# VectorE adds the steps and makes tiles in both passes of a two-layer graph aggregation, and the setup normalises first and gathers 36 tiles

### What is the reference?

```python
h = maximum(layernorm(x), 0)
# two SAGE layers (first pass: 128 -> 256; second pass: 256 -> 128)
agg = segment_sum(h[src], dst, 12500) * inv_deg
h = relu(concat([h, agg], 1) @ W1 + b1)
agg = segment_sum(h[src], dst, 12500) * inv_deg
x = x + log_softmax(concat([h, agg], 1) @ W2 + b2)
# then layernorm, relu, a projection and two transformer convolutions
# over the same edges (4 heads), which the change does not touch
```

### What does the change do?

VectorE no longer copies finished blocks. TensorE writes each step's product by itself into one of eight places of PSUM (two groups of four), and VectorE adds it to the block's sums in SBUF, in the order of the steps; the sums are zeroed in groups of four blocks on the way. Between its adds VectorE makes columns of a tile, 16 per group, as ScalarE does in the second pass: 40 tiles of the first pass (from the ninth on) and 48 more of the second. For this the first pass loads its table into SBUF and turns it, four blocks per group from the fifth group on, and the own part of the hidden layer reads the turned table and no longer loads and turns its blocks. In the setup VectorE does the norm ahead of the step tables, GpSimd's three subtractions move to VectorE, two tiles' groups (8 gathers) are issued before the row gathers and seven (28) after them, into a ring that the first pass takes over. Several tables (banks, ends and beginnings of blocks) are no longer built or loaded.

The diff, cut to its core:

```diff
+AHEAD = 9
+FIRST_AHEAD = 2
+FIRST_MADE = 4 * SETS
+TURN_AT = 4
 setup_phase, gpsimd
+                for h in range(2):
+                    pool.wait_ge(norm.stored[h], 16 * (NG // 2))
+                for k in range(FIRST_AHEAD):
+                    gather(k)
                 pool.wait_ge(steps_ready, 1)
                 for n, (lo, hi) in enumerate(HALVES):
                     for j in range(lo, hi):
                         pool.indirect_dma_start(rec[:, j, :], None, edge_rows,
...
-                    pool.tensor_tensor(pen[:, lo:hi, 1:P], df[:, lo:hi, 1:P], df[:, lo:hi, 0:P - 1], ALU.subtract).then_inc(pen_step, 1)
...
+                for k in range(FIRST_AHEAD, AHEAD):
+                    gather(k)
 setup_phase, vector
+                for n in range(NG + 1):
+                    if n < NG:
+                        norm.front_vector(dve, n)
+                    if n > 0:
+                        norm.back_vector(dve, n - 1)
                 dve.wait_ge(last_in, 32)
...
+                places()
+                records(0)
+                penalties(0)
                 records(1)
 sage_edges
+        makers, since = (BY_VECTOR, FIRST_MADE) if keeps else (BY_BOTH, 0)
+        banks, turn_at = (1, TURN_AT) if keeps else (2, 0)
...
-        ps = psum("ps_sums", [P, SUM_BANKS * 512])
+        ps = psum("ps_sums", [P, 2 * GR, 256])
 sage_edges, gpsimd
-                    for k in range(RG):
+                    for k in range(begun if lap == 0 else 0, RG):
                         gather(lap, k)
 sage_edges, scalar, release
-                    top = act.value_load(newest[0:1, bass.ds(c * KG + k, 1)], min_val=1, max_val=NB)
...
-                    act.wait_ge(bank_free, top)
 sage_edges, vector
-                def flush(block, b):
...
+                def make(k, nodes, lo, hi):
+
+                    for i in range(lo, hi):
+                        tile, e = divmod(k * COLS + i, P)
+                        node = dve.snap(nodes[i], donate=True, min_val=0, max_val=N - 1)
+                        ins = dve.tensor_copy(msgT[:, makers.index(VECTOR), tile % 2, e:e + 1], t.qreg[:, bass.ds(node, 1)])
+                        if e == P - 1:
+                            ins.then_inc(cols_made[1], 1)
...
+                def group(n, at):
+
+                    zero(n)
+                    nodes = nodes_of(n + 2)
+                    dve.wait_ge(sums_ready, n + 1)
+                    before = None
+                    for i in range(GR):
+                        if i == 0 and n > 0:
+                            dve.wait_ge(added, n)
+                        if before is not None:
+                            chain.need(before)
+                        acc = t.acc[:, bass.ds(at[(n * GR + i) % (CH // 2)] * MW, MW)]
+                        ins = dve.tensor_tensor(acc, acc, ps[:, n % 2 * GR + i, 0:MW], ALU.add)
+                        if i < GR - 1:
+                            before = chain.mark(ins)
+                        else:
+                            ins.then_inc(added, 1)
+                        if nodes is not None:
+                            make(n + 2, nodes, COLS // GR * i, COLS // GR * i + COLS // GR)
+                    if keeps and 0 <= n - turn_at < TURNS:
+                        enter_blocks(n - turn_at)
+                    if n in last_cols:
+                        entered(last_cols[n])
...
 sage_edges, tensor, chunk_sums
                         pe.wait_ge(sel_ready, m + 1)
+                        if m >= 2:
+                            pe.wait_ge(added, m - 1)
                         for i in range(GR):
                             j = (k * GR + i) % (CH // 2)
-                            last = pe.matmul(ps[:, bass.ds(to[j] * 512, MW)], sel[:, h * CH + k * GR + i, :],
-                                             msg[:, bass.ds(at[j] * MW, MW)], start=False, stop=False, skip_group_check=True)
+                            last = pe.matmul(ps[:, m % 2 * GR + i, 0:MW], sel[:, h * CH + k * GR + i, :],
+                                             msg[:, bass.ds(at[j] * MW, MW)], start=True, stop=True)
```

More of the change, by code:

```diff
@@ L65 @@
 EARLY = 8
-SUM_BANKS = 4
+ZEROED = 4
 BEHIND = RG // 2
+AHEAD = 9
+FIRST_AHEAD = 2
 HELD = 16
@@ L83, with made_tile, maker_of, is_made @@
 LAST_MADE = (MADE - 1) // SETS * PERIOD + MADE_AT[(MADE - 1) % SETS]
-assert MADE * P % COLS == 0 and LAST_MADE < E // P
+assert MADE * P % COLS == 0 and LAST_MADE + VECTOR < E // P
 MAKING = MADE * P // COLS
[L88 to L99, removed]
+def made_tile(k, maker):
+    return k // SETS * PERIOD + MADE_AT[k % SETS] + maker
+def maker_of(tile, makers):
+    for maker in makers:
+        for q in range(SETS):
+            if (tile - maker - MADE_AT[q]) % PERIOD == 0:
+                return maker, q
+    return None
+def is_made(tile, makers, since):
+    at = maker_of(tile, makers)
+    return at is not None and made_tile(since, at[0]) <= tile <= LAST_MADE + at[0]
+def place_of(tile, makers):
+    at = maker_of(tile, makers)
+    if at is None:
+        return tile % RING
+    return RING + (MADE_PLACES if at[0] == SCALAR else 0) + at[1] + SETS * (tile // PERIOD % 2)
 LAST_COLS = {-(-P * (k + 1) // COLS) - 1: k for k in range(MADE)}
 TURN = 4
+LOAD_AT = 3
 TURNS = -(-NB // TURN)
-def last_use_of(made):
-    tile = made // SETS * PERIOD + MADE_AT[made % SETS]
+def last_use_of(tile):
     return min(tile + NB, STEPS - 1) // GR + 1
-def rows_landed(k, lap):
+def rows_landed(k, lap, makers, since):
     tiles = [(n * RG + k) * GR + i for n in range(lap + 1) for i in range(GR)]
-    return sum(not is_made(tile) for tile in tiles)
+    return sum(not is_made(tile, makers, since) for tile in tiles)
 assert NB % GB == 0 and NC_ % 2 == 0 and SJ * P == STEPS
@@ L224, in declare_sums, with declare_ring, setup_phase @@
     t.acc = ctx.enter_context(nc.sbuf_tensor("sums", [P, NB * AW], F32))
-def setup_phase(nc, t, x, edge_rows, last_dst):
+def declare_ring(nc, t, ctx):
+    t.ring = ctx.enter_context(nc.sbuf_tensor("ring", [P, (RING + MADE_PLACES) * MW], F32))
+    t.ring_src = ctx.enter_context(nc.sbuf_tensor("ring_src", [P, 2, SB], I32))
+    t.ring_src_in = [nc.alloc_semaphore(f"ring_src_in{b}") for b in range(2)]
+    t.ring_gathered = [nc.alloc_semaphore(f"ring_gathered{k}") for k in range(RG)]
+def setup_phase(nc, t, x, edge_rows, last_dst, src_cols):
     with room(nc, "setup") as (sb, psum, sem):
@@ L299, in _ @@
                 with nc.allow_non_contiguous_dma("small tables"):
+                    norm.sync(sp)
                     sp.dma_start(lastd[:, :], last_dst.partition_broadcast(P)).then_inc(last_in, 16)
                     sp.dma_start(lastr[:, :], last_dst.rearrange(by_row, p=P)).then_inc(last_in, 16)
-                    norm.sync(sp)
+                    for b in range(2):
+                        sp.dma_start(t.ring_src[:, b, :], src_cols[:, b * SB:b * SB + SB]).then_inc(t.ring_src_in[b], 16)
                     sp.wait_ge(rows_ready, 1)
-                    for table, rows_i in ((t.slot_d, slot), (t.need_d, need), (t.last_d, lastuse), (t.bank_d, bank), (t.top_d, begun_i),
+                    for table, rows_i in ((t.need_d, need), (t.last_d, lastuse),
                                           (t.b_d.rearrange("c b -> (c b)"), bi)):
@@ L338, in _, with gather @@
                     pool.memset(pen[:, :, lo:hi], 1.0).then_inc(pen_zero, 1)
+                def gather(k):
+                    for j in range(k * GR, k * GR + GR):
+                        to = place_of(j, BY_VECTOR)
+                        pool.indirect_dma_start(t.ring[:, to * MW:to * MW + D], None, t.h_d,
+                                                bass.IndirectOffsetOnAxis(ap=t.ring_src[:, 0, j:j + 1],
+                                                                          axis=0)).then_inc(t.ring_gathered[k], 16)
+                pool.wait_ge(t.ring_src_in[0], 16)
+                for h in range(2):
+                    pool.wait_ge(norm.stored[h], 16 * (NG // 2))
+                for k in range(FIRST_AHEAD):
+                    gather(k)
                 pool.wait_ge(steps_ready, 1)
@@ L359, in _, with records @@
                 link(dve.tensor_scalar(first[:, :], first[:, :], 0.0, None, ALU.max))
+                def records(n):
+                    lo, hi = HALVES[n]
+                    full = [P, hi - lo, P]
+                    of = slice(lo, hi)
+                    dve.wait_ge(rows_in[n], 16 * (hi - lo))
+                    link(dve.tensor_copy(df[:, of, :], rec[:, of, 0:P]))
+                    link(dve.tensor_tensor(rel[:, of, :], df[:, of, :], bc(b128[:, of], 2, full), ALU.subtract))
+                    link(dve.tensor_scalar(inblk[:, of, :], rel[:, of, :], 0.0, None, ALU.is_ge))
+                    link(dve.scalar_tensor_tensor(inblk[:, of, :], rel[:, of, :], P - 1.0, inblk[:, of, :],
+                                                  ALU.is_le, ALU.mult))
```

(156 more changed lines are left out.)

187 lines of the change are left out of this document (82 added, 105 removed).

### What does the profiler show before the change?

The page is one execution under the profiler, slowest core; times in us unless marked ns, Lnnn a source line. Parts: engine busy times, 40 slices in busy tenths (PEclk is TensorE's granted clock), DMA queues, the critical chain, the costliest instruction groups (busy, mean ns, idle before and its releaser), DMA issues. The chain is left out here.

```text
span 8775.3 us, 130707 instructions
## 1 busy us (share of the span) xinstructions
PE 5228.4 (60%) x25255; PEld 4456.6 (51%) x25255; DVE 3720.5 (42%) x10804; ACT 3208.8 (37%) x13039; POOL 6265.5 (71%) x6563
## 2 busy tenths in 40 slices
PE   2565555557555555554666666666676666666666
PEld 1554444445444444443555555555555555555553
DVE  4000000002000000002777777777787777777778
ACT  4555555554333333332422222222222222222222
POOL 4777777773777777776677777777557777777776
PEclk8667766778555555556877777777797777777777
DMA  5555555557444444444666767767636776676673
GB/s 177 177 171 178 176 176 178 174 172 233 129 122 122 122 122 122 122 121 145 204 217 216 222 214 219 219 213 224 190 132 217 220 219 217 216 222 217 216 224 104
DMA packets 748041, 1597.27 MB, mean 182 GB/s; under 512 B 194928, under 2 KB 402185, under 8 KB 727293
## 3 DMA queue, kind: packets, MB, share of 16 engines
q10 hardware_dynamic: 344768, 846.48, 28.8%
q0 software_dynamic: 249536, 614.81, 24.4%
q1 hardware_dynamic: 152956, 127.62, 4.7%
HBM read 1268.68 MB, written 319.67 MB: 181 GB/s over the span
## 5 line engine op out<-in xcount | busy, mean ns | idle before, releaser
L1740 POOL DMA_INDIRECT conv_held<-key_value,conv_src x3128 | 2993.2, 957 | 1149.9 <-issue 908.6
L2098 ACT ACTIVATE conv_kv<-conv_held 128x256 f32 x3320 | 1107.7, 404 | 2829.2 <-POOLq L1729 1371.9
L890 POOL DMA_INDIRECT second_msg<-sage_hidden_projected,second_src x1516 | 1430.3, 943 | 585.9 <-issue 457.5
L890 POOL DMA_INDIRECT first_msg<-sage_in,first_src x1564 | 1475.6, 943 | 499.0 <-issue 475.8
L1980 PE MATMUL conv_ps_sums<-conv_kv,conv_sel 128*128 128x136 f32 x6640 | 1377.5, 365 | 574.6 <-DVE sums L1890 535.4
L1980 PEld LDWEIGHTS conv_ps_sums<-conv_kv,conv_sel 128*128 128x128 f32 x6640 | 1196.0, 258 | 732.1 <-DVE sums L1890 542.3
L1965 PE MATMUL conv_ps_query<-query_table,conv_selT 128*128 x6640 | 1230.9, 343 | 513.5 <-DMA conv_selT<-selections_turned 371.1
L1965 PEld LDWEIGHTS conv_ps_query<-query_table,conv_selT 128*128 128x128 f32 x6640 | 1082.6, 244 | 592.2 <-issue 590.3
L1108 PE MATMUL second_ps_sums<-second_msg,second_sel 128*128 x3328 | 828.3, 429 | 798.1 <-ACTq L960 797.0
L1108 PE MATMUL first_ps_sums<-first_msg,first_sel 128*128 x3328 | 710.8, 379 | 871.1 <-ACTq L960 871.0
L1890 DVE TENSOR_TENSOR sums<-sums,conv_ps_sums 128x136 f32 x3320 | 969.0, 292 | 574.1 <-DVE sums L1890 221.9
(11 more groups left out here) (270 smaller groups left out, 4522.9 us busy)
## 6 DMA issues: line engine op xcount, KB each, us to landing
conv_selT<-selections_turned ACTq DMA_DIRECT2D x414, 512.0 KB
conv_sel<-selections ACTq DMA_DIRECT2D x414, 512.0 KB
selections<-first_sel ACTq DMA_DIRECT2D x52, 2048.0 KB
selections_turned<-first_selT ACTq DMA_DIRECT2D x416, 256.0 KB
second_sel<-selections ACTq DMA_DIRECT2D x104, 1024.0 KB
conv_held<-key_value,conv_src POOLq DMA_INDIRECT x3128
first_msg<-sage_in,first_src POOLq DMA_INDIRECT x1564
second_msg<-sage_hidden_projected,second_src POOLq DMA_INDIRECT x1516
```

The lines of the kernel that those rows point to most:

```text
L890: pool.indirect_dma_start(msg[:, to * MW:to * MW + D], None, table, bass.IndirectOffsetOnAxis(ap=src[:, lap % 2, j:j + 1], axis=0)).then_i ...
L1740: pool.indirect_dma_start(held[:, (g * GR + i) % HELD, :], None, t.kv_d, bass.IndirectOffsetOnAxis(ap=src[:, lap % 2, j:j + 1], axis=0)).t ...
L2098: last = act.activation(kv[:, place_of_step(c * CH + j), :], held[:, bass.ds(from_tiles[j // (CH // 2)][j % (CH // 2)], 1), :].rearrange(" ...
```

### How long did it take before?

| | |
|---|---|
| median time | 8779.62 us |
| profiled execution, its span | 8777.11 us, 8775.3 us |
| first gather of the first pass starts | 121.12 us |
| POOL, share of the span | 6265.5 us (71%) |
| DVE | 3720.5 us (42%) |
| ACT | 3208.8 us (37%) |
| PE | 5228.4 us (60%) |

### What was expected?

Both aggregation passes were taken as bound by GpSimd's gathers, 1.25 us per tile. 8780 us less 155 for 124 fewer gathers, plus 30 (15 setup, 15 waits and slower gathers), gives 8655 us, range 8605 to 8745.

### Faster or slower?

The kernel now needs 1.5% less time.

The changed kernel takes 8649.68 us (median of 4 runs, 8642.17 to 8659.63) against 8781.37 us for the kernel before in the same comparison: 131.7 us less, a ratio of 0.985 with a 95% interval of 0.9836 to 0.9864. The profiled span is 8640.4 us, 134.9 us under the 8775.3 us of before.

What follows compares the result with a forecast made beforehand.

Steps and rivals of the forecast that it cites:

- Gathers times their pace: Both aggregation passes: 124 fewer GpSimd gathers on the path at 1.247 us each, 155 us saved.
- The setup gives back 15 us: Setup: VectorE's critical work becomes serial behind the load of x, 36 gathers fit beside it; growth put at 15 us.
- 15 us for short waits and slower gathers: Added for short waits between the engines and slightly slower gathers beside a busy VectorE: 15 us.
- VectorE's price per group: VectorE per four steps: 1.2 loading, 1.7 columns, 0.8 adds, 0.3 block numbers, 4.0 us in sum.
- It fits, by a tenth: VectorE's 4.0 us per group stays under GpSimd's 3.53 gathers or 4.4 us per group.
- The other side that it named: Register loads and waited adds make VectorE the bound, 5.1 us per group for some 760 groups: 9130 us; slower 0.09.

### Why was the prediction right, and where a step was off?

**The cause.** The kernel gained 131.7 us because 124 gathers left the path: both aggregation passes are a row of GpSimd gathers at 943 ns plus about 304 ns of issue each, before and after, and 76 fewer in the first pass and 48 fewer in the second shortened the stretches from first to last gather by 91.9 and 59.9 us. With VectorE's made tiles taken out again, and the rest of the change kept, the kernel took 8754.59 us, 0.9975 of before; with also no gathers in the setup it took 8786.44 us, 1.0007 of before, with both passes at 1951.1 and 1891.1 us, just as before the change. Adding the steps on VectorE gives nothing by itself.

**Gathers times their pace: held.** The forecast took 124 x 1.247 = 155 us; the two stretches gave 151.7. That the pace would not suffer much beside a busy VectorE held as well: 944 and 943 ns against 943. The Trainium skill (SBUF — State Buffer, "Who interferes with whom") says that a VectorE instruction with at most one SBUF input, outside the two-port modes, does not contend with GpSimd. The adds, with one operand in PSUM, agree with it: the gathers beside them did not lengthen. Nor did they beside the copies of one column.

**The setup gives back 15 us: nearly held.** It gave back 18.9 us. Without the gathers in the setup the first pass began at 127.48 us instead of 140.05, against 121.12 before the change, so 6.4 us is the new order and 12.6 us is the 36 gathers. The forecast said that these fit beside VectorE's work; they did not fit altogether. The last table store was issued by 115.9 us and the last early gather started at 133.2. They still paid: without them the kernel took 8678.07 us, 28 us more by the medians.

**15 us for short waits and slower gathers: hardly there.** GpSimd waited at most 2.4 and 8.6 us for free places in the ring in the two passes. In spans the forecast of 125 us less became 134.9 us less: 151.7 us from the two passes and 3.1 us from the rest, less 18.9 us in the setup and 1.0 us between the passes. So the forecast of 8655 us stood close to the measured 8649.68 us.

**VectorE's price per group: mis-sized. "It fits, by a tenth" did not hold in the first pass, and the forecast of the time held there by luck.** The forecast was 4.0 us of VectorE work per group (1.2 us of register loading, 1.7 us for 16 columns, 0.8 us for four adds, 0.3 us for block numbers) against GpSimd's 3.53 gathers or 4.4 us. Two terms were off.

The chain of VectorE and TensorE takes longer. With 8 and 16 useless column copies added, 0.24 us of VectorE's time per 8, the group took 4.80 and 5.06 us in the first pass and 4.45 and 4.71 us in the second, which puts the changed kernel's own chain at about 4.55 and 4.2 us. Its groups really went at 4.59 us in the first pass, and at 4.18 us in a stretch of the second where the sums caught up. The adds and columns were as forecast: an add and four columns take 0.61 us, so all of a group 2.4 us, not 2.5. Between the last column of a group and the next add lie 1.7 to 2.2 us on average (4.18 and 4.59 less 2.4) where the forecast had 1.5 (1.2 and 0.3): the register load shows as 1.2 us, and how the rest divides between other loads and the waits from group to group between VectorE and TensorE no run separates.

And 3.53 gathers are the second pass's number, where ScalarE makes tiles as well. In the first pass 3.63 are left, 4.53 us. So there VectorE's chain was the slower one already, by some 0.05 us per group. TensorE's products waited 387.7 us of 1300 for VectorE's adds, and with VectorE's tiles taken out 1.9 us. It cost no time since a ring of 64 gathered tiles lies between the two engines, and GpSimd's lead over the sums grew only from 17 to 30 tiles over 288 groups. With 8 copies more it was too much: GpSimd waited 38.0 us for free places and the kernel took 50.1 us of span more; with 16 more, 222.6 us. The forecast did not count this ring. The other side that it named, VectorE as the bound at 5.1 us per group and 9130 us, was the right danger but it was priced too high, by 0.5 us per group in the first pass and 0.9 in the second, and without the ring in the sum.

### What carries over to other kernels?

Where one engine issues equal pieces back to back, count the pieces that a change takes off it and multiply by its pitch from the trace; work moved to an idle engine costs nothing until that engine's whole chain per group, loads and handshakes included, reaches the same pitch, and a buffer between the two hides a chain that is a little slower for as long as its places last. Count pieces and pace for each stage by itself. Don't read an engine's room from its idle time or from what ended it: give it a little useless work in two sizes and see where the period starts to grow. An early start of the bound engine's work pays only by the part that really hides: here 36 gathers in the setup took 42.0 us off the pass and put 12.6 us on the setup.

### What did the runs show of the hardware that was not expected?

**Gathers stretch beside some VectorE instructions and not beside others.** In the passes a gather's issue stayed at 944 ns. In the setup after the change, it did not (timeline, VectorE and POOL):

```profile
98.10 2.39 POOL L363 DMA_INDIRECT ring<-sage_in,ring_src  x1 [0.30 <-issue]
99.00 1.37 DVE L412 TENSOR_SCALAR sums<-sums 128x2328 f32<-128x2328 f32 x1
100.29 1.08 DVE L394 CAST sums<-query_table 128x896 f32<-128x896 int32 x1
100.80 0.94 POOL L363 DMA_INDIRECT ring<-sage_in,ring_src  x1 [0.30 <-issue]
...
106.66 0.94 POOL L363 DMA_INDIRECT ring<-sage_in,ring_src  x1 [0.30 <-issue]
...
111.81 1.57 DVE L412 TENSOR_SCALAR sums<-sums 128x2716 f32<-128x2716 f32 x1
111.89 2.31 POOL L363 DMA_INDIRECT ring<-sage_in,ring_src  x1 [0.30 <-issue]
```

The gather at 98.10 us takes 2.39 us and ends at 100.49, just after VectorE's 1.37 us instruction on 2328 columns in SBUF ended at 100.37. The one at 111.89 started while the same line of VectorE, on 2716 columns, was at work (111.81 to 113.38 us), and ended 0.82 us after it. The mean of the 36 is 1079 ns. The Trainium skill (SBUF — State Buffer, "Who interferes with whom") says that `copy`, `cast` and `tensor_scalar` can run in a mode that takes the port pair shared with GpSimd, and that the other engine then blocks until the instruction is over; the gather at 111.89 us agrees. Not every case is so plain: the cast at 100.29 us left the gather beside it at 0.94 us, and a gather at 96.41 us took 1.39 us beside two subtractions (TENSOR_TENSOR) of 762 and 768 columns in SBUF. It matters little here, about 5 us over the 36 gathers (36 x 0.136 us); no run here tries such an instruction in a pass.

**A second column copy from the same register costs about a third of the first.** Six copies between two adds take 0.06 us more than four, and eight 0.12 more, so 0.03 us per extra copy, while four columns with registers of their own follow each other in 0.41 us, 0.09 us apart. The copies' own durations (143 to 150 ns) overlap and don't set the pitch. This suggests, and does not show, that a column's price lies mostly in taking up its register for the address, which the profile does not count as busy; no run takes that apart further.
